# VectorE's batches written out, and ScalarE's normalisation of h2 at the end of its step

**Profile.** The page is one execution under the profiler, slowest core; times in us unless marked ns, Lnnn a source line. Parts: engine busy times, 40 slices in busy tenths (PEclk is TensorE's granted clock), DMA queues, the critical chain, the costliest instruction groups (busy, mean ns, idle before and its releaser), DMA issues. The chain is left out here.

```text
span 1067.4 us, 22586 instructions
## 1 busy us (share of the span) xinstructions
PE 913.2 (86%) x6666; PEld 733.6 (69%) x6666; DVE 669.2 (63%) x2123; ACT 616.6 (58%) x1413; POOL 395.4 (37%) x402
## 2 busy tenths in 40 slices
PE   6587898898888988988989986318999999999996
PEld 3264576576665656655756754217999999999996
DVE  3686676676766766766867764234566566566553
ACT  2287567667666865865767772014555555555553
POOL 1043301501502421421322023224577666677555
PEclk9899898899999998999999999558999999999999
DMA  7788746746746844845944714178578658676443
GB/s 222 136 184 214 196 99 119 196 97 129 199 105 135 194 102 115 195 105 128 202 113 119 175 55 115 45 210 279 130 187 207 151 149 223 138 179 141 92 86 62
DMA packets 98048, 158.13 MB, mean 148 GB/s; under 512 B 12916, under 2 KB 58741, under 8 KB 97070
## 3 DMA queue, kind: packets, MB, share of 16 engines
q1 hardware_dynamic: 80862, 124.13, 48.4%
q0 software_dynamic: 17104, 33.10, 13.1%
HBM read 104.23 MB, written 65.76 MB: 159 GB/s over the span
## 5 line engine op out<-in xcount | busy, mean ns | idle before, releaser
L655 ACT ACTIVATE probs<-s_bank,neg_max 128x512 f32<-128x512 f32 (+3 forms) x512 | 255.7, 540 | 129.5 <-DVE neg_max L933 127.6
L933 DVE CUSTOM_DVE_ANT_0 s_bank<-s_bank,bias_w 128x512 f32<-128x512 f32 (+3 forms) x512 | 241.0, 512 | 36.5 <-issue 20.1
L511 PE MATMUL t_bank<-ident,probs 128*128 128x128 f32 x1280 | 218.1, 287 | 28.8 <-DVE probs_t L942 24.0
L490 PE MATMUL s_bank<-k_st,q_st 128*128 128x512 f32 (+3 forms) x512 | 177.7, 390 | 23.7 <-DMA k_st<-qk_d 11.8
L511 PEld LDWEIGHTS t_bank<-ident,probs 128*128 128x128 f32 x1280 | 150.7, 147 | 64.6 <-DVE probs_t L942 36.9
L1282 PE MATMUL h_bank<-x_hi,w_hi 128*128 128x256 f32 x560 | 158.8, 284 | 1.5 <-DVE x_lo L1403 1.5
L1282 PE MATMUL h_bank<-x_lo,w_hi 128*128 128x256 f32 x560 | 159.4, 285 | 0.0
L1282 PE MATMUL h_bank<-x_hi,w_lo 128*128 128x256 f32 x560 | 158.8, 284 | 0.0
L664 ACT COPY probs_t<-t_bank 128x512 f32<-128x512 f32 (+1 forms) x256 | 123.8, 484 | 55.6 <-PE t_bank L511 55.4
L490 PEld LDWEIGHTS s_bank<-k_st,q_st 128*128 128x128 f32 x512 | 92.4, 201 | 69.1 <-ACT probs L655 37.1
L1472 POOL DMA_INDIRECT out_x<-y_sb,goal x70 | 110.3, 1576 | 39.5 <-issue 20.9
(11 more groups left out here) (186 smaller groups left out, 1633.8 us busy)
## 6 DMA issues: line engine op xcount, KB each, us to landing
q_st<-qk_d SPq DMA_DIRECT2D x128, 128.0 KB, 4.5
k_st<-qk_d SPq DMA_DIRECT2D x128, 128.0 KB, 4.5
rows_d<-pad_d SPq DMA_DIRECT2D x24, 521.0 KB, 6.5
raw<-in_w_all SPq DMA_DIRECT2D x48, 256.0 KB, 3.2
tile_m<-rows_d SPq DMA_DIRECT2D x35, 265.0 KB, 3.4
tile_x<-rows_d SPq DMA_DIRECT2D x36, 256.0 KB, 3.4
qk_d<-part_hi SPq DMA_DIRECT2D x32, 256.0 KB, 4.2
qk_d<-part_lo SPq DMA_DIRECT2D x32, 256.0 KB, 4.5
```

The source lines that it names most:

```text
L490: mm = pe.matmul(s_bank[n % 4][:, col:col + w], q_st[m][:, hl, j * P:(j + 1) * P], k_st[m][:, hl // 2, 0:w], start=True, stop=True)
L511: mm = pe.transpose(t_bank[n % 2][:, col:col + P], probs[h % 4][:, src:src + P], k.ident[:])
L655: nc.scalar.activation(probs[i % 4][:, P_AT[j]:P_AT[j] + w], s_bank[(3 * i + slot) % 4][:, col:col + w], ACT.Exp, bias=neg_max[:, i % 4, j ...
L933: v.tensor_tensor_reduce(s, s, k.bias_w[:, i, T - w:T], -1.0, BIG, ALU.add, ALU.min, neg_max[:, i % 4, j:j + 1]).then_inc(biased, 1)
```

**Old kernel.**

| | before |
|---|---|
| median of 3 runs | 1069.49 us (1063.67 to 1073.67) |
| the profiled execution | 1069.73 us |
| its span | 1067.4 us |
| TensorE matmul busy | 913.2 us (86%) |
| VectorE busy | 669.2 us (63%) |
| ScalarE busy | 616.6 us (58%) |
| GpSimd busy | 395.4 us (37%) |
| one batch in the middle | 76.7 us |

**Computes.**

```python
h = _layernorm(x) * (1 + ca) + sa
x = x + ga * attention(h)          # q k^T / sqrt(D) + rel_bias, causal softmax, times v, projection
h = _layernorm(x) * (1 + cb) + sb  # "h2" in the kernel
x = x + gb * experts(h)            # top-2 gates of softmax(h Wg^T); silu(h W1) * (h W3), then W2, with low-rank parts
```

**Modification.** VectorE's program calls `written_out` in place of `each_batch`, with the same body: six copies of it with a number for the batch, so that every count waited for is a constant. The other engines keep `each_batch`. In ScalarE's step 10 the four instructions that normalise h2 move from behind the second group of exponentials to the end of the step.

```diff
+def written_out(body):
+
+    body("first", 0)
+    for b in range(1, B - 1):
+        body("loop", b)
+    body("last", B - 1)
+    body("end", B)
...
                     if kind != "end":
                         exps(kind, b, i, (1,))
-                    if i == NORM_STEP and kind in ("loop", "last"):
-
-                        act.wait_ge(shift_step, 2 * b)
-                        for tt in range(TT):
-                            ins = nc.scalar.activation(rows[:, tt, 0:C], x1[:, tt, :], ACT.Identity, bias=shift[:, tt:tt + 1],
-                                                       scale=rstd[1][:, tt:tt + 1])
-                        ins.then_inc(normed[1], 1)
                     if part and part[2] == len(PV_PARTS) - 1:
                         copy_sums(kind, b, i, *part[:2])
...
                     for name in reads_of(kind, i, 1):
                         if name not in LONG:
                             task(kind, b, name)
+                    if i == NORM_STEP and kind in ("loop", "last"):
+
+                        act.wait_ge(shift_step, 2 * b)
+                        for tt in range(TT):
+                            ins = nc.scalar.activation(rows[:, tt, 0:C], x1[:, tt, :], ACT.Identity, bias=shift[:, tt:tt + 1],
+                                                       scale=rstd[1][:, tt:tt + 1])
+                        ins.then_inc(normed[1], 1)
 
             each_batch(act, body)
...
-            each_batch(dve, body)
+            written_out(body)
```

**Effect.** New time over old: 0.970, so faster.

The changed kernel takes 1036.25 us (median of 4 runs, 1035.5 to 1037.49) against 1068.74 us (4 runs, 1063.67 to 1073.67): a ratio of 0.970, 95% interval 0.965 to 0.974, 32.5 us less.

What follows compares the result with a forecast made beforehand. TensorE was taken as the attention stage's busiest engine, its losses at fixed places of each batch as what can be won. 16 + 11 = 27 us off 1069.5 gave about 1043 us, range 1032 to 1059 us.

Steps and rivals of the forecast that it cites:

- VectorE's returns: Attention stage, VectorE's batch loop: removing five issue waits saves TensorE's 3.2 us wait for probs_t each time, 16 us.
- the moved normalisation: ScalarE's step 10: the y_un copy goes first, saving 19.3 us over seven waits; 8 us come back, 11 us stay.
- the transposes of h2 would absorb a later start of GpSimd: After the move, GpSimd starts on h2 some 2 us later, which the transposes of h2 were expected to absorb.
- The rival: ScalarE's loop hides an equal return wait, an edge gives 1 us, moved work delays exponentials: about 1064 us; within 1%: 0.1.

**Why the prediction was right, and its gain too small.**

The prediction was 1043 us, within 1032 to 1059; the kernel takes 1036.25 us. The gain was forecast as 16 us for VectorE's returns and 11 us for the moved normalisation, 27 us in all, and is 32.5 us. Both mechanisms held. That the sum came so near was in part luck: the returns were priced too low, the normalisation too high by about as much, and two further terms, the clock of the matmuls and what is lost behind the attention stage, were left out and have opposite signs.

**The main cause: VectorE's program no longer returns to the top of its loop.** Each return had held VectorE for about 4 us between two instructions, at a place where ScalarE and then TensorE had nothing to do until VectorE's next result. With the loop kept and only the normalisation moved, the kernel takes 1056.87 us, so with the move in place the returns are worth 20.6 us of the 32.5, and in that run they stand as five issue waits of 19.2 us in all. (Written out alone, with the normalisation left where it was, the kernel gained 14.9 us.) A loop with two returns in place of five, and the same computed counts, takes 1043.92 us with two such waits, 7.5 us in all: the cost goes with the returns, not with the counts. A dummy reduction of 4.14 us in their place, without any loop, takes 1055.81 us: the stop is enough to explain nearly all of the cost. What VectorE does while it stands is not in the records of its work. The page "Runtime: NRT & Kernel Launch" of the Trainium skill, section "Instruction fetch mechanics", says that fetching ahead is purely sequential and that a taken branch out of the small window that was fetched waits for a transfer. The runs agree as far as they go: the packets of one instruction queue are 54 with five returns, 46 with two and 40 with none, about three a return, and straight code shows no such wait.

**The step that was too small: the returns were priced at 5 x 3.2 = 16 us, by TensorE's wait.** TensorE is the busiest engine, so its idle time was taken as the price. But at a return VectorE set the pace: the step between two exponentials took 7.93 to 8.15 us and takes 3.92 to 3.93 us now, so the whole 4 us came off, 20.4 us over five. Where the stop was put back by a reduction, a batch also took 4.0 to 4.4 us more, and not 3.2. TensorE's wait was shorter than the stop because it still had 1.9 us of matmuls for further queries to do, which it would have fitted in without the stop.

**The normalisation was priced too high: 11 us were forecast, about 7 us are its own, and 11.8 us were measured with the move alone.** The forecast took the whole wait for y_un as saved, 2.77 us in each of seven batches, and let 1.2 us of it come back. The saved wait is 2.77 - 0.82 = 1.95 us a batch. About half of that comes back, for the most part as a new wait of 0.73 us for the next exponentials. In the one batch of the kernel before whose matmuls all ran at the full clock here, the way from the exponential of step 10 to the transposes of h2 in step 13 took 13.24 us, against 12.29 us now: 0.95 us, or 6.7 us in seven batches, by estimate from that one. Over all seven it fell by 12.8 us. What is over came from the next point, so that 11 and 11.8 us agree is luck. That the transposes of h2 would absorb a later start of GpSimd was right: they wait no longer than before.

**What the sum left out: TensorE's clock behind a stop.** Before, six of the seven waits for y_un of 2.8 us, and four of the five stops at a return, were followed by matmuls at a granted clock of 0.50, which is 1.2 GHz, for one to a few microseconds; in one batch, the eight matmuls behind the wait for y_un took 1.50 us and take 1.06 us now. Groups of four transposes at over 0.8 us in place of 0.60 were 18 and are 1. In the attention stage the same 3734 matmuls are busy for 507.4 us in place of 528.3 us.

Not all of this is on the path. Where a reduction put the 4 us stops back, and nothing else, the slow groups rose from 1 to 8, but the batches became longer by hardly more than the stops (4.0 to 4.4 us for 4.14). Two other places show a price. One is the way from step 10 to step 13, where 12.8 - 6.7 = 6.1 us went beyond the moved work. The other is the step with the router, where VectorE's wait for TensorE was 1.75 and 2.44 us in the two batches at 0.50 and about 0.3 us in the others: 3.6 us more. Such a wait need not land in full: with the stops put back by a reduction, one batch has it at 1.95 us and is hardly longer for it. In the kernel before, the lengths of the batches, from one normalisation to the next, fit, against the same batch of the kernel after. The one with no slow group became 5.2 us shorter, which is its stop of 4.2 us and the 0.95 us of the normalisation; the other four with a return became 5.5 to 8.4 us shorter. Together, 20.4 us for the returns, 6.7 us for the normalisation and, if they landed in full, 9.7 us at these two places make 36.8 of the 38.7 us by which the attention stage became shorter; the rest is open. The parts alone gave 11.8 and 14.9 us, both together 32.4 us. These extra 5.7 us, uncertain by about 4, fit the clock, since with either part alone 11 or 14 slow groups were left, but no run set the clock apart from the waits.

**The rival fell.** It was that ScalarE's loop has an equal stop at its return, hidden in its wait for VectorE, so that a return would give only 1 us. With only VectorE written out the kernel takes 1053.76 us, 14.9 us less and not 5, and ScalarE waits 1.03 us at its own returns, ended by VectorE's result, against 1.09 us at the exit of its loop where nothing returns. In the kernel after, TensorE's loop shows no wait at its returns either.

**What came back.** The attention stage is 38.7 us shorter, the kernel 32.5. About 6.4 us are lost behind it: 2.8 us before the last router result, where the granted clock of that stretch fell from 0.73 to 0.67, 2.2 us in the experts' matmuls and 2.1 us behind the last of them, less 0.7 us between the router and the experts. What makes these longer is open.

**What to carry to other kernels.**

A loop's return can be read off a profile: an issue wait of the same length, at the same place in the body, once a pass less one; if the other engines have nothing left to do there, the whole length is the price, whichever engine is busiest overall. Price a wait on the path by the step from one result to the next on the engine that sets the pace, not by the busiest engine's idle time. And before summing waits, look at TensorE's instructions behind them: where the granted clock falls and another engine waits for those matmuls, as in the step with the router here, the slow clock can cost time of its own; where none waits for them, as behind the reduction put in, a stop costs its length. Two stops removed together may then be worth more than the two apart.

**What the runs showed of the hardware that was not expected.**

The return to the top of a loop with a long body cost VectorE 3.7 to 4.2 us each time, but the returns of ScalarE and TensorE, in the same kernel with bodies of the same 16 steps, cost nothing that a record shows: with VectorE written out, ScalarE waited 1.03 us there, for VectorE, and TensorE not at all. The page "Runtime: NRT & Kernel Launch" of the Trainium skill, section "Instruction fetch mechanics", gives TensorE a larger instruction memory than the others, which would fit TensorE but not by itself ScalarE; no run here shows how many instructions each of them keeps.

TensorE's clock fell to 0.50 not only after long idle stretches but behind most single stops of 2.8 to 3.2 us, in a stage where it was busy for 88% of the time (528.3 of 597.1 us), and in two batches in the step with the router, where no such stop stood just ahead. Behind the longest stop at a return, 3.37 us, and behind one of the seven waits of 2.8 us it stayed at 1.00. Behind the 0.82 us waits for y_un that are left in the kernel after, no group of transposes was slow.
